# Attention scores that wait for each part of z by itself, with the low part's product last

### Which function is being tuned?

```python
def _L1_attn_ref(e_s, Wqk, Wvk):
    qe = jnp.einsum('bsd,hed->bhse', e_s, Wqk)
    scores = jnp.einsum('bqd,bhkd->bhqk', e_s, qe)
    ak = jax.nn.softmax(scores, axis=2)
    ws = jnp.einsum('bhqk,bkd->bhqd', ak, e_s)
    hk = jnp.einsum('bhqd,hod->bhqo', ws, Wvk)
    ...
h = _L0_tok_ref(...)
h = h + _L0_attn_ref(_layernorm(h, axis=-1), ...)
h = h + _L0_ffn_ref(_layernorm(h, axis=-1), ...)
h = h + _L1_attn_ref(_layernorm(h, axis=-1), L1_attn_Wqk, L1_attn_Wvk)
h = h + _L1_ffn_ref(_layernorm(h, axis=-1), ...)
```

### Which lines change?

The five products of each bank of scores change their order: the one with the low part goes from third to fifth. The common wait for all three parts of z is taken apart. Ahead of the first product TensorE now waits for the cast of that bank's high part, ahead of the two products with part 2 for that part, and ahead of the last product for that bank's low part. Amounts of work and other engines' programs stay as they were.

```diff
                 if on(n):
-                    for i in range(3):
-                        pe.wait_ge(z_out[i], n - j + HG)
                     e, zz = et[:, slot], z[half]
                     for odd in range(2):
                         o = bank[odd][:, :].rearrange("p (a b) -> p a b", a=HP)
                         high, low, b = (zz[:, i, odd, :, cols] for i in range(3))
                         wait(pe, exped[odd], n)
+                        pe.wait_ge(high_out[odd], n - j + HG)
                         pe.matmul(o, e[:, AH, cols], high, start=True, stop=False)
                         pe.matmul(o, e[:, AL, cols], high, start=False, stop=False)
-                        pe.matmul(o, e[:, AH, cols], low, start=False, stop=False)
+                        pe.wait_ge(z_out[2], n - j + HG)
                         pe.matmul(o, e[:, BH, cols], b, start=False, stop=False)
-                        pe.matmul(o, e[:, BL, cols], b, start=False, stop=True).then_inc(s_in[odd], 1)
+                        pe.matmul(o, e[:, BL, cols], b, start=False, stop=False)
+                        pe.wait_ge(z_out[odd], n - j + HG)
+                        pe.matmul(o, e[:, AH, cols], low, start=False, stop=True).then_inc(s_in[odd], 1)
```

### Where does the old version spend its time?

How to read it: one execution, slowest core, us unless ns; L and a number is a source line. 1 busy time by engine, 2 the same in 40 slices (tenths; PEclk the granted TensorE clock), 3 DMA queues, 4 the chain that set the end, 5 groups by cost and what they waited for, 6 DMA issues and landing times. The chain is left out here.

```text
span 1162.6 us, 25845 instructions
## 1 busy us (share of the span) xinstructions
PE 1034.6 (89%) x7658; PEld 929.4 (80%) x7659; DVE 664.5 (57%) x1819; ACT 583.3 (50%) x2016; POOL 291.3 (25%) x571
## 2 busy tenths in 40 slices
PE   4788999964799999589999999999999999859998
PEld 3556999864799999488888888888888888748998
DVE  3422788762411111256677777777777776566775
ACT  1211333312344444156767767667677677655552
POOL 7602467551600000234521221221212211010000
PEclk9875999876899999789999999999999999969999
DMA  4645500017011111001100000000000000000001
GB/s 118 184 139 192 184 12 24 24 38 207 28 41 41 41 41 37 28 19 37 42 2 2 0 0 0 0 0 0 0 0 0 0 0 1 1 1 19 27 28 38
DMA packets 33143, 46.37 MB, mean 40 GB/s; under 512 B 4912, under 2 KB 27915, under 8 KB 32319
## 3 DMA queue, kind: packets, MB, share of 16 engines
q1 hardware_dynamic: 22286, 32.01, 8.9%
q0 software_dynamic: 4608, 9.44, 3.0%
q10 hardware_dynamic: 6192, 4.23, 1.1%
HBM read 27.83 MB, written 14.75 MB: 37 GB/s over the span
## 5 line engine op out<-in xcount | busy, mean ns | idle before, releaser
L1163 ACT ACTIVATE wz_a<-bank,attend_free 128x128 f32<-128x128 f32 x512 | 181.5, 367 | 140.5 <-DVE attend_free L1209 138.9
L1209 DVE TENSOR_REDUCE attend_free<-bank 128x4 f32<-128x512 f32 x128 | 87.5, 685 | 39.7 <-PE bank L1080 38.9
L1090 PE MATMUL bank<-tokens_turned,wz_high_and_b 128*128 128x256 f32 x384 | 108.2, 282 | 0.7 <-ACT tokens_turned L1181 0.7
L1092 PE MATMUL bank<-tokens_turned,wz_low 128*128 128x256 f32 x384 | 108.7, 283 | 0.0
L1093 PE MATMUL bank<-tokens_turned,wz_high_and_b 128*128 128x256 f32 x384 | 108.5, 283 | 0.0
L1091 PE MATMUL bank<-tokens_turned,wz_high_and_b 128*128 128x256 f32 x384 | 108.4, 282 | 0.0
L1094 PE MATMUL bank<-tokens_turned,wz_high_and_b 128*128 128x256 f32 x384 | 107.8, 281 | 0.0
L1038 POOL TENSOR_TENSOR attend_free<-attend_free,keep 128x1 f32<-128x1 f32 x64 | 12.2, 191 | 375.2 <-DVE attend_free L1291 375.2
L1163 ACT ACTIVATION_READ_ACCUMULATOR wz_a<-bank,attend_free 128x1 f32 x512 | 104.4, 204 | 0.0
L867 PE MATMUL bank<-turned 128*128 128x128 f32 x468 | 93.3, 281 | 8.0 <-issue 5.8
L897 ACT ACTIVATE turned<-bank 128x384 f32<-128x384 f32 x78 | 37.2, 490 | 120.6 <-PE bank L868 90.9
(11 more groups left out here) (292 smaller groups left out, 2975.6 us busy)
## 6 DMA issues: line engine op xcount, KB each, us to landing
wide<-in_w_e SPq DMA_DIRECT2D x4, 1152.0 KB
sorted_x<-wide SPq DMA_DIRECT2D x1, 3744.0 KB, 14.7
turned<-sorted_x SPq DMA_DIRECT2D x39, 96.0 KB, 1.9
sorted_y<-turned ACTq DMA_DIRECT2D x39, 96.0 KB, 1.6
wide<-in_w_e SPq DMA_DIRECT2D x4, 768.0 KB
out<-forward_free SPq DMA_DIRECT2D x32, 96.0 KB, 1.6
keep<-rows SPq DMA_DIRECT2D x8, 378.0 KB
wz_a<-in_wz SPq DMA_DIRECT2D x1, 1632.0 KB, 7.1
```

What stands on the lines that cost most here:

```text
L1090: pe.matmul(o, wz[:, 0, m], src[:, AH, :], start=True, stop=False)
L1092: pe.matmul(o, wz_low[:, m], src[:, AH, :], start=False, stop=False)
L1163: ins = act.activation(probs[:, par, a, :], bank[i][:, S * p:S * (p + 1)], ACT.Exp, bias=neg[:, par, a:a + 1], accum_out=sums[:, par, a:a ...
L1209: dve.tensor_reduce(neg[:, par, HP * odd:HP * (odd + 1)], bank[odd][:, :].rearrange("p (a b) -> p a b", a=HP), X, ALU.max, negate=True).th ...
```

### How fast was the old version?

| | before |
|---|---|
| median of 3 runs | 1163.42 us |
| profiled execution, its own time | 1164.41 us |
| its span in the trace | 1162.6 us |
| TensorE products busy | 1034.6 us (89%) |
| TensorE weight loads busy | 929.4 us (80%) |
| VectorE busy | 664.5 us (57%) |
| ScalarE busy | 583.3 us (50%) |
| GpSimd busy | 291.3 us (25%) |
| TensorE products busy, 640 to 720 us | 76.58 of 80 us |
| VectorE and ScalarE busy, 640 to 720 us | 57.92 and 57.81 of 80 us |

### Did it help?

Change in run time: -2.6%.

The changed kernel took 1134.99 us (median of 4 runs, 1131.34 to 1136.28) beside 1163.66 us for the kernel before: 28.7 us less, ratio 0.9744 with a 95% interval of 0.9702 to 0.9786. The forecast was 1158 us, with a range from 1149 to 1163.

The account below looks back on a forecast made before the run. The prediction took the loop over the other engines to bound the attention stage: 16 x 0.26 is 4 us, plus perhaps 1 or 2 us at the stage's start, hence 1158 us, between 1149 and 1163.

Parts of the forecast that it names:

- The named wait: Attention stage: TensorE waits for VectorE's subtraction making z's low part, once in four substeps, 14.9 us in 14 waits; change removes it.
- The way to a slower kernel: Scores: three waits inside the sequence stall TensorE some 0.05 us in each of 64 substeps, loop gives nothing; 3 us, 1166 us.
- the wait moves: Product with the probabilities: TensorE, 1.08 us early, waits there about 0.8 us; 0.26 us per four substeps stays, 4 us.
- the loop over maximum, exponentials, casts and subtractions: Attention stage, other engines: TensorE's wait is this loop's visible end; exponentials come only about 0.26 us earlier.
- The ceiling: Attention stage, were TensorE alone the limit: about 16 waits of 1.06 us give back 17 us, ending at 1146 us.
- the longer waits: Start of the attention stage: longer waits there may give 1 or 2 us more.

### Why was the prediction wrong?

**The main cause.** TensorE no longer waits, at the start of the scores, for VectorE's last subtractions, which make the low parts of z. Taking the waits apart while the products kept their old order already took the kernel from 1161.76 to 1136.96 us; the new order with the common wait left it at 1162.75 us. Of the 28.7 us, the traces show 27.7 us as this earlier start: 25.5 us from the first to the last scores of the attention stage, as 1.49 us in each four substeps of the steady part and more at its two ends, and 2.2 us ahead of the very first scores. The last 1 us is not shown to come from the change. With each bank waiting for its own low part, so that the even heads no longer wait for the odd ones, 18.6 of the 25.5 us came (the kernel took 1142.66 us); starting on the high part gave the other 6.9.

**What was right.** The forecast named the right wait, saw that the products with the high part and with part 2 could start about 1.08 us earlier, that the low part would be written by the time it is needed, and that the order by itself changes nothing. The named wait comes in the third substep of each four; the stretch from the product with the probabilities to these scores did fall, from 2.02 to 0.92 us. The way to a slower kernel (several waits inside the sequence costing 0.05 us per substep, a figure that no row gave) did not show: from the second on, the products of the scores start 0.23 us apart before and after.

**The step that failed: the wait moves.** The prediction held that the loop over maximum, exponentials, casts and subtractions would let only 0.26 us per four substeps through, and that TensorE would wait about 0.8 us at the product with the probabilities, which had started 0.20 us after the last exponential. That product takes the probabilities of the substep before: in the code it reads the other half of the buffer and waits for a count one lower. The 0.20 us were two engines keeping step, not a release. After the change, in one third substep, it starts at 709.52, and the last exponential of that substep only at 710.05; in all third substeps of the steady part it starts 0.43 to 0.54 us ahead of that exponential. So nothing stopped TensorE there, and it kept the whole time it had gained: 1.49 us per four substeps.

**The loop was not the limit that it seemed.** VectorE's maximum waited for scores in much of the stage, so the loop itself was slowed by TensorE's late start. The forecast read one such wait of 0.28 us as all that the loop could gain; the second maximum of the same substep had waited 0.46 us more:

```profile
721.05 0.69 DVE L1209 TENSOR_REDUCE attend_free<-bank 128x4 f32<-128x512 f32 x1 [0.46 <-PE bank L1080]
```

Two of the waits over the attention stage (what waited, for what: us in total, times, longest), before and after:

```profile
ACT wz_a L1163 <- DVE attend_free L1209: 138.9, 65, 3.2
DVE attend_free L1209 <- PE bank L1080: 38.9, 86, 1.6
```

```profile
ACT wz_a L1164 <- DVE attend_free L1210: 119.8, 64, 2.4
DVE attend_free L1210 <- PE bank L1081: 1.3, 4, 0.4
```

VectorE's wait for scores fell from 38.9 to 1.3 us. The 38.9 us are some 2.4 us in each four substeps, more than the 1.49 us that were gained. ScalarE's wait for the maximum fell from 138.9 to 119.8 us. The maximum now starts later within its substep (2.44 us after the start of the scores in one third substep, 1.42 before), and this does little harm: in the code its exponentials are next needed when the following scores overwrite the bank, and the one wait of TensorE's products for them that the trace names is 0.8 us long, in the stage's last substep.

**The ceiling was too low as well.** The forecast priced TensorE alone at 17 us, 16 named waits of 1.06 us. The measured gain is larger because a second wait for the same subtraction stood ahead of the first substep of each four, 0.33 us between starts, and because waits were longer at the stage's ends: by substep starts the first 8 and the last 7 gave 4.5 and 3.4 us, and the wait ahead of the very first scores 2.2 us. The forecast had allowed 1 or 2 us for the longer waits. The profile of before put the second wait down to issue:

```profile
700.89 1.29 DVE L1239 TENSOR_TENSOR z<-bank,z 128x512 fp32r<-128x512 f32 x2 [0.21 <-ACT z L1173]
...
701.85 0.27 PE L1147 MATMUL bank<-wz_high_and_b,tokens_turned 128*128 128x192 f32 x1
702.28 0.47 PE L1076 MATMUL bank<-z,tokens_turned 128*128 128x512 f32 x1 [0.16 <-issue]
```

The subtraction ends at 702.18 and the scores start at 702.28; the row shows 0.16 us of idle, but the starts are 0.43 us apart, and after the change 0.11 (718.77 and 718.88):

```profile
718.77 0.27 PE L1148 MATMUL bank<-wz_high_and_b,tokens_turned 128*128 128x192 f32 x1
718.88 0.42 PE L1075 MATMUL bank<-z,tokens_turned 128*128 128x512 f32 x1
```

With the waits taken apart in those substeps alone, this stretch fell from 2.16 to 1.83 us and the kernel took 1153.3 us beside 1163.83; with them apart in the third substeps alone it took 1146.47 us beside 1161.76. The idle that a row shows for TensorE is less than the time lost, since a product's end in the trace overlaps the next start (256-column products are 0.28 us long and start 0.12 us apart). The Trainium skill, "Perfetto Trace Analysis", section "Tensor Engine Instruction (MATMUL, LD_WEIGHTS)", says that the profiler works out a product's end from its size and does not observe it; the 0.28 and 0.12 us just given fit that, but no run here shows how the ends are made.

**What stays open.** After the change the stretch ahead of the third substep is 0.92 us, while 0.77 was reached when only that substep's waits were taken apart; between 560 and 980 us the trace names ScalarE's cast for two such waits of TensorE's products, 0.9 us together. What would be gained there was not tried.

### What carries over to other kernels?

When a large operand is made in parts by several engines, let the consumer wait for each part ahead of the product that reads it: here the split of one wait was worth 2.1 to 2.6%, and the order of the products hardly mattered. Before arguing that a removed wait will come back elsewhere, check in the code which iteration's result the next consumer reads; two starts that fall together in a trace are not yet a dependency. And measure a wait by the starts of TensorE's rows against an undisturbed neighbour, not by the idle time alone.

### What did the runs show that was not expected?

A named wait of 1.06 us and an unnamed pause of 0.33 us were waits for the same subtraction, and the unnamed one grew to 0.85 us when the named one alone was removed, so that half of a repair gave 15.4 of 25.5 us in the stage. Added waits inside a row of products cost nothing that shows: in the changed kernel the 512-column products of the scores, from the second on, still start 0.23 us apart.
